# Column attention: PSUM split three and three between scores and transposed scores, bank-wise maxima, scores one head further ahead

### Which function is being tuned?

```python
def _L0_xattn_ref(q, k, v):          # b, 256, 512; 8 heads of 32 rows
    qh = q.reshape(b * h, d // h, m)
    kh = k.reshape(b * h, d // h, -1)
    vh = v.reshape(b * h, c // h, -1)
    qk = jnp.einsum('bdm,bdn->bmn', qh, kh) * scale
    sm = jax.nn.softmax(qk, axis=-1)
    ret = jnp.einsum('bmn,bcn->bcm', sm, vh)
    return ret.reshape(b, c, m)
...
x = x + jnp.tanh(g_xattn[0]) * _L0_xattn_ref(_layernorm(x, axis=-1), ctx_2048, ctx_2048)
```

### Which lines change?

`ps_s` goes from four banks to a ring of three, `ps_st` from two banks to a ring of three. One reduction covers one bank of 512 columns instead of two banks. The scores run one head further ahead: during the four steps of tile t, PE makes heads 1, 2 and 3 of tile t+1 and head 0 of tile t+2, and the reductions, the maxima transfers and the reciprocals are reordered to fit. In a step, `values` now comes last, and the evacuation moves from the end of step 0 into step 1.

```diff
@@ -146,10 +146,10 @@
     STACK = 3 * ROWS
     NT = D // P
     QUAD = 4
+    RING = 3
     QUADS = TILES // QUAD
     NORM_STEPS = RSQRT_STEPS + 1
     SCALE = float(np.float32(1.0) / np.sqrt(np.float32(ROWS)))
-    PAIRED = (0, 1, 2, 3)
     x_t = row_major(x_in).rearrange("(t p) d -> p t d", p=P)
     ctx_t = row_major(ctx_in).rearrange("(t p) d -> t p d", p=P)
 
@@ -180,8 +180,8 @@
         denominators = sb("denominators", [P, D])
         recip = sb("recip", [P, D])
         scaled = sb("share", [P, D])
-        ps_s = ctx.enter_context(nc.psum_tensor("ps_s", [P, NT, D], F32))
-        ps_st = [ctx.enter_context(nc.psum_tensor(f"ps_st{n}", [P, D], F32)) for n in range(2)]
+        ps_s = [ctx.enter_context(nc.psum_tensor(f"ps_s{n}", [P, D], F32)) for n in range(RING)]
+        ps_st = [ctx.enter_context(nc.psum_tensor(f"ps_st{n}", [P, D], F32)) for n in range(RING)]
         ps_od = [ctx.enter_context(nc.psum_tensor(f"ps_od{n}", [P, D], F32)) for n in range(2)]
 
         x_loaded = [sem(f"x_loaded{q}") for q in range(QUADS)]
@@ -258,7 +258,7 @@
             def move_max(t, h):
                 if t >= TILES:
                     return
-                sp.wait_ge(reduced, 2 * (HEADS * t + h) + 2)
+                sp.wait_ge(reduced, NT * (HEADS * t + h) + NT)
                 sp.dma_start(q_stack[STACK:STACK + 1, t % 3, h, :].bitcast(F32),
                              maxima[:, h, :].bitcast(F32)).then_inc(max_row[t % 2][h], 16)
 
@@ -274,16 +274,17 @@
             for h in every:
                 move_max(0, h)
             stack_q(1, every)
+            move_max(1, 0)
             for t in range(TILES):
                 load_ctx(t + 3)
                 stack_k(t + 2, every)
-                move_max(t + 1, 0)
+                move_max(t + 1, 1)
                 stack_q(t + 2, every)
-                move_max(t + 1, 1)
+                move_max(t + 1, 2)
                 if t % QUAD == 1:
                     load_x(t // QUAD + 3)
-                move_max(t + 1, 2)
                 move_max(t + 1, 3)
+                move_max(t + 2, 0)
                 if t == TILES - 6:
                     for n in raw:
                         sp.dma_start(raw[n][:], weights[n].rearrange("(k p) n -> p k n", p=P)
@@ -387,7 +388,7 @@
                 wait(act, pv_done, NT * (t - 1))
                 dst = bass.AP(tensor=v_ones[:].tensor, offset=v_ones[:, t % 2].offset,
                               ap=[v_ones[:].ap[0], (4 * ROWS, 2 * NT), (3 * ROWS, 2), (1, ROWS)])
-                nc.scalar.activation(dst, ps_st[n % 2][:].rearrange("p (m o r) -> p m o r", o=2, r=ROWS),
+                nc.scalar.activation(dst, ps_st[n % RING][:].rearrange("p (m o r) -> p m o r", o=2, r=ROWS),
                                      ACT.Copy, scale=c["gates"][:, 0:1]).then_inc(ring_read, 1)
 
             def exps(t, k, h):
@@ -395,7 +396,7 @@
                 act.wait_ge(ring_filled, n + 1)
                 if h == 0:
                     wait(act, pv_done, NT * t + k - 1)
-                nc.scalar.activation(probs[:, k % 2, h, :], ps_st[n % 2][:], ACT.Exp, scale=SCALE
+                nc.scalar.activation(probs[:, k % 2, h, :], ps_st[n % RING][:], ACT.Exp, scale=SCALE
                                      ).then_inc(ring_read, 1)
 
             def evacuate(t, dst, bank):
@@ -419,6 +420,9 @@
             for t in range(TILES):
                 for k in range(NT):
                     exps(t, k, 0)
+                    if k == 1:
+                        evacuate(t - 1, even, 0)
+                        evacuate(t - 1, odd, 1)
                     exps(t, k, 1)
                     if k == 2:
                         norm(t + 3)
@@ -426,9 +430,6 @@
                         q_hi(t + 3)
                     exps(t, k, 2)
                     exps(t, k, 3)
-                    if k == 0:
-                        evacuate(t - 1, even, 0)
-                        evacuate(t - 1, odd, 1)
                     if k == 1:
                         k_hi(t + 3)
                     if k == 2:
@@ -468,9 +469,9 @@
                 n = HEADS * t + h
                 if t >= 1:
                     dve.wait_ge(max_row[(t - 1) % 2][h], max_rows(t - 1))
-                for j in range(2):
-                    dve.wait_ge(s_done, 2 * n + j + 1)
-                    nc.vector.tensor_reduce(maxima[:, h, 2 * j:2 * j + 2], ps_s[:, 2 * j:2 * j + 2, :], AX,
+                for j in range(NT):
+                    dve.wait_ge(s_done, NT * n + j + 1)
+                    nc.vector.tensor_reduce(maxima[:, h, j:j + 1], ps_s[(NT * n + j) % RING][:], AX,
                                             ALU.max).then_inc(reduced, 1)
 
             def reciprocals(t, half):
@@ -489,16 +490,18 @@
                 statistics(t)
             for h in range(HEADS):
                 maxes(0, h)
+            maxes(1, 0)
             for t in range(TILES):
-                maxes(t + 1, 0)
+                maxes(t + 1, 1)
+                reciprocals(t - 2, 1)
+                maxes(t + 1, 2)
                 statistics(t + 2 * QUAD - 1)
                 if t % QUAD == 0:
                     rstd_chain(t // QUAD + 1)
-                maxes(t + 1, 1)
-                maxes(t + 1, 2)
+                maxes(t + 1, 3)
+                maxes(t + 2, 0)
                 reciprocals(t - 1, 0)
-                maxes(t + 1, 3)
-                reciprocals(t - 1, 1)
+            reciprocals(TILES - 2, 1)
             reciprocals(TILES - 1, 0)
             reciprocals(TILES - 1, 1)
 
@@ -509,31 +512,29 @@
                     return
                 n = v_item(t)
                 pe.wait_ge(ctx_loaded[t % 3], 16 * (t // 3 + 1))
-                wait(pe, ring_read, n - 1)
+                wait(pe, ring_read, n - RING + 1)
                 for k in range(NT):
-                    mm = nc.tensor.transpose(ps_st[n % 2][:, P * k:P * k + P], ctx_nat[:, t % 3, P * k:P * k + P],
+                    mm = nc.tensor.transpose(ps_st[n % RING][:, P * k:P * k + P], ctx_nat[:, t % 3, P * k:P * k + P],
                                              c["ident"][:])
                 mm.then_inc(ring_filled, 1)
 
             def scores(t, h, j):
                 if t >= TILES:
                     return
-                n = HEADS * t + h
+                n = HEADS * NT * t + NT * h + j
                 if h == 0 and j == 0:
                     pe.wait_ge(stacked[t % 3], stack_full(t))
-                wait(pe, reduced, 2 * n + j - 1)
+                wait(pe, reduced, n - RING + 1)
                 q = q_stack[0:STACK, t % 3, h, :].rearrange("r (p j) -> r j p", j=NT)
-                for k in (2 * j, 2 * j + 1):
-                    mm = nc.tensor.matmul(ps_s[:, k, :], q[:, k, :], k_stack[0:STACK, t % 3, h, :],
-                                          start=True, stop=True)
-                mm.then_inc(s_done, 1)
+                nc.tensor.matmul(ps_s[n % RING][:], q[:, j, :], k_stack[0:STACK, t % 3, h, :],
+                                 start=True, stop=True).then_inc(s_done, 1)
 
             def scores_t(t, k, h):
                 n = item(t, k, h)
                 if k == 0:
                     pe.wait_ge(max_row[t % 2][h], max_rows(t))
-                pe.wait_ge(ring_read, n - 1)
-                nc.tensor.matmul(ps_st[n % 2][:], k_stack[:, t % 3, h, P * k:P * k + P], q_stack[:, t % 3, h, :],
+                wait(pe, ring_read, n - RING + 1)
+                nc.tensor.matmul(ps_st[n % RING][:], k_stack[:, t % 3, h, P * k:P * k + P], q_stack[:, t % 3, h, :],
                                  start=True, stop=True).then_inc(ring_filled, 1)
 
             def values(t, k):
@@ -542,7 +543,7 @@
                 pe.wait_ge(ring_read, item(t, k, HEADS - 1) + 1)
                 if k == 0:
                     wait(pe, evacuated, 2 * t)
-                for h in PAIRED:
+                for h in range(HEADS):
                     col = 2 * ROWS * (h // 2)
                     mm = nc.tensor.matmul(ps_od[h % 2][col:col + 2 * ROWS, :], v_ones[:, t % 2, k, h, :],
                                           probs[:, k % 2, h, :], start=(k == 0), stop=(k == NT - 1))
@@ -551,22 +552,27 @@
             pe.wait_ge(preset, 2)
             v_transpose(0)
             for h in range(HEADS):
-                scores(0, h, 0)
-                scores(0, h, 1)
+                for j in range(NT):
+                    scores(0, h, j)
+            for j in range(NT):
+                scores(1, 0, j)
             for t in range(TILES):
                 for k in range(NT):
-                    scores(t + 1, k, 0)
+                    ahead = (t + 1, k + 1) if k + 1 < HEADS else (t + 2, 0)
+                    scores(*ahead, 0)
                     scores_t(t, k, 0)
-                    scores(t + 1, k, 1)
+                    scores(*ahead, 1)
                     scores_t(t, k, 1)
+                    scores(*ahead, 2)
+                    scores_t(t, k, 2)
+                    scores_t(t, k, 3)
+                    if k == 2:
```

(6 more changed lines are left out.)

### What did one profiled run look like?

The page is one execution under the profiler, slowest core; times in us unless marked ns, Lnnn a source line. Parts: engine busy times, 40 slices in busy tenths (PEclk is TensorE's granted clock), DMA queues, the critical chain, the costliest instruction groups (busy, mean ns, idle before and its releaser), DMA issues. The chain is left out here.

```text
span 2013.9 us, 26787 instructions
## 1 busy us (share of the span) xinstructions
PE 1822.7 (91%) x9064; PEld 1350.2 (67%) x9064; DVE 1343.9 (67%) x2310; ACT 755.4 (38%) x1406; POOL 621.1 (31%) x544
## 2 busy tenths in 40 slices
PE   3999999999995899999999832999999999999996
PEld 1444444444442788988988731788888878888885
DVE  4677777777673788888888755666555555555553
ACT  2666666666663222222222210333333323232321
POOL 3344444444442000000000000324344434434342
PEclk9999999999998899999999955999999999999998
DMA  5455555544641101111011130324353333344232
GB/s 162 126 133 136 144 142 132 138 121 121 162 101 36 35 36 63 35 59 62 31 62 63 34 123 21 105 84 120 93 155 115 105 111 99 128 124 117 93 99 27
DMA packets 122994, 194.05 MB, mean 96 GB/s; under 512 B 34184, under 2 KB 34184, under 8 KB 122896
## 3 DMA queue, kind: packets, MB, share of 16 engines
q1 hardware_dynamic: 100880, 146.62, 24.7%
q0 software_dynamic: 13312, 29.38, 6.5%
q10 hardware_dynamic: 8704, 16.78, 2.2%
HBM read 104.36 MB, written 25.17 MB: 64 GB/s over the span
## 5 line engine op out<-in xcount | busy, mean ns | idle before, releaser
L473 DVE TENSOR_REDUCE maxima<-ps_s 128x2 fp32r<-128x1024 f32 x256 | 301.4, 1219 | 152.1 <-PE ps_s L527 152.1
L398 ACT ACTIVATE probs<-ps_st 128x512 f32<-128x512 f32 x512 | 286.0, 601 | 212.9 <-PE ps_st L536 201.7
L1444 POOL TENSOR_TENSOR w_lo<-w_raw,w_hi 128x512 fp32r<-128x512 f32 x128 | 222.8, 1741 | 427.5 <-ACT w_hi L1437 427.4
L547 PE MATMUL ps_od<-probs,v_ones 128*64 128x512 f32 x1024 | 250.1, 607 | 12.1 <-ACT odd L407 11.2
L1652 DVE CAST hidden_hi<-hidden 128x512 fp32r<-128x512 f32 x128 | 56.8, 444 | 304.2 <-ACT hidden L1602 155.3
L1602 ACT ACTIVATE hidden<-ps_h 128x512 f32<-128x512 f32 x128 | 76.6, 599 | 462.2 <-PE ps_h L1725 462.2
L1451 DVE TENSOR_TENSOR w_lo<-w_raw,w_hi 128x512 fp32r<-128x512 f32 x128 | 217.0, 1696 | 0.0
L1725 PE MATMUL ps_h<-rows_t_hi,w_hi 128*128 128x512 f32 x512 | 206.1, 403 | 4.7 <-issue 3.3
L536 PE MATMUL ps_st<-q_stack,k_stack 97*128 97x512 f32 x512 | 205.8, 443 | 4.6 <-ACT probs L398 2.2
L1725 PE MATMUL ps_h<-rows_t_lo,w_hi 128*128 128x512 f32 x512 | 203.8, 398 | 0.0
L1725 PE MATMUL ps_h<-rows_t_hi,w_lo 128*128 128x512 f32 x512 | 203.4, 397 | 0.0
(11 more groups left out here) (235 smaller groups left out, 3464.7 us busy)
## 6 DMA issues: line engine op xcount, KB each, us to landing
w_raw<-in_L_ffn_W SPq DMA_DIRECT2D x64, 1024.0 KB, 7.3
k_stack<-k_nat SPq DMA_DIRECT2D x128, 128.0 KB, 2.5
q_stack<-q_nat SPq DMA_DIRECT2D x128, 128.0 KB, 2.9
x_res<-in_x SPq DMA_DIRECT2D x8, 1024.0 KB, 5.6
ctx_nat<-in_ctx SPq DMA_DIRECT2D x32, 256.0 KB, 3.0
k_stack<-k_nat SPq DMA_DIRECT2D x128, 64.0 KB, 2.2
q_stack<-q_nat SPq DMA_DIRECT2D x128, 64.0 KB, 2.7
mem_raw<-in_ctx SPq DMA_DIRECT2D x16, 512.0 KB, 3.6
```

The source lines that it names most:

```text
L398: nc.scalar.activation(probs[:, k % 2, h, :], ps_st[n % 2][:], ACT.Exp, scale=SCALE).then_inc(ring_read, 1)
L473: nc.vector.tensor_reduce(maxima[:, h, 2 * j:2 * j + 2], ps_s[:, 2 * j:2 * j + 2, :], AX, ALU.max).then_inc(reduced, 1)
L547: mm = nc.tensor.matmul(ps_od[h % 2][col:col + 2 * ROWS, :], v_ones[:, t % 2, k, h, :], probs[:, k % 2, h, :], start=(k == 0), stop=(k == ...
L1444: self.nc.gpsimd.tensor_tensor(self.w1[1][:, r], self.raw(t)[0], self.w1[0][:, r], ALU.subtract).then_inc(self.w1_lo_done, 1)
```

### How long did it take before?

| | |
|---|---|
| median of three runs | 2018.44 us (2016.87 to 2023.13) |
| the profiled execution, its span | 2015.7 us, 2013.9 us |
| granted TensorE clock, whole span | 0.963 |
| stretch 302 to 590 us (column attention, steady) | 288.00 us, granted clock 1.00 |
| busy there: PE, DVE, ACT, POOL | 272.94, 213.69, 188.96, 128.28 us |
| stretch 590 to 640 us | PE busy 38.44 of 50.00 us, granted clock 0.98 |
| stretch 640 us to the end | 1373.90 us, granted clock 0.95 |

### Did it help?

New time over old: 0.9977, so close to no change.

| | before | after |
|---|---|---|
| median | 2018.29 us (20 runs) | 2013.93 us (20 runs) |
| ratio to the kernel before | | 0.9977, 95% interval 0.9968 to 0.9986 |
| span of the profiled execution | 2013.9 us | 2012.1 us |
| steady tile of column attention, mean of 25 | 18.30 us | 18.20 us |
| smallest and largest of those 25 | 18.05, 18.56 us | 17.63, 19.10 us |

The kernel is 4.4 us faster, a gain of 0.23%, where 19 us were forecast. A tile is measured from one context load to the next, from the third load of the kernel on. The stage of column attention ends 3.7 us earlier.

The account below looks back on a forecast made before the run. A loop through SyncE's queue was to bind: 0.5, 2.6, 0.6, 11.4 and 2.5 sum to 17.6 us a tile. A gain of 0.65 us over about 30 tiles gives 19 us: 1999 us, range 1982 to 2014.

Parts of the forecast that it names:

- PE sets the tile: Column attention before the change: PE sets the 18.30 us tile, with 1.95 us of values in each of four steps.
- some matmuls wait for a transposed bank: Eight score matmuls take 2.6 us, some waiting because only two transposed banks exist; the change removes most of those waits.
- PE alone would need about 16 us a tile: After the change, with most bank waits gone, PE by itself was estimated to need about 16 us a tile.
- a loop through SyncE's queue: Expected to bind: each tile's stacking waits for reductions of scores the previous stacking released, via the maxima transfer; 17.6 us.
- The size of that loop: Sum of 0.5 until VectorE starts, 2.6 reductions, 0.6 maxima issue, 11.4 context load to last stacking, 2.5 landing: 17.6 us.
- its last term: Last stacking transfer's issue until PE starts: 2.2 us in the quiet start, 2.5 us taken under load.
- The other terms: Start of VectorE 0.5 us, four reductions 2.6, maxima transfer's issue 0.6, context load to last stacking transfer 11.4.
- The forecast's gain of 0.65 us a tile: Column attention: each tile gains 0.65 us rather than more than 2; about 30 tiles give 19 us.
- the way to a loss: Transfers land 0.5 us later, queue hesitates every time, VectorE's reductions start late: 18.5 us a tile, 2024 us; slower 0.08.
- VectorE behind other work: Part of the slower case: VectorE's reductions start behind other work; no separate size given.
- The total was forecast to stay near 15.5 us a tile: VectorE: reductions grow from 1.22 us for two banks to 0.65 us for one; total stays near 15.5 us.

### Why was the prediction wrong?

The main cause of the small gain: the change lowered the undisturbed tile of column attention from 18.30 to 17.63 us, but its new order made PE wait in 12 of 27 tiles for the stacking, the 16 transfers that copy the split queries and keys into `q_stack` and `k_stack`, and the mean came out at 18.20 us. Putting a single transfer, the one that carries the maxima of the head made ahead, behind the next key stacking brought the kernel to 1994.01 us, 22 us under the kernel before (ratio 0.9886). Making in each step the scores of tile t+1's own head again, without the shift by one head, and leaving the rest of the change, brought 1998.38 us (0.9907).

In the profiled executions, with that transfer moved, the last values of column attention start at 608.38 us instead of 626.03, 17.65 us earlier. Of these, 11.5 us are the matmuls' twelve waits for the stacking, all gone, and 3.1 us are the step after the longest of them, which ran at a granted clock of 0.53. The other 3 us were not traced to a cause.

Point by point:

- **That PE sets the tile and some matmuls wait for a transposed bank: held in kind.** Values cost 1.95 us a step before and after. With that transfer moved and the transposed banks put back to two, the kernel took 2130.42 us, 136 us more than with three. So in the order with values last the third bank is needed. The order before had values between the second and third transposed product, and its tile took 18.30 us with two banks: from 60 to 560 us its weight loads for transposed products waited 17.1 us for ScalarE's exponentials, against 63.5 us in the run with two banks and values last. How much of the step from 18.30 to 17.63 us comes from the third bank, the new order and the maxima by the bank, each alone, was not tried.
- **That PE alone would need about 16 us a tile: wrong.** The undisturbed tile is 17.63 us, and it is PE's. One step of the kernel after, on PE (timeline; start us, us, engine, line, operation):

```profile
302.58 0.63 PE L529 MATMUL ps_s<-k_stack,q_stack 96*128 96x512 f32 x1
303.05 0.41 PE L537 MATMUL ps_st<-q_stack,k_stack 97*128 97x512 f32 x1
303.29 0.39 PE L529 MATMUL ps_s<-k_stack,q_stack 96*128 96x512 f32 x1
303.52 0.40 PE L537 MATMUL ps_st<-q_stack,k_stack 97*128 97x512 f32 x1
303.76 0.40 PE L529 MATMUL ps_s<-k_stack,q_stack 96*128 96x512 f32 x1
304.00 0.71 PE L537 MATMUL ps_st<-q_stack,k_stack 97*128 97x512 f32 x2
304.54 0.40 PE L529 MATMUL ps_s<-k_stack,q_stack 96*128 96x512 f32 x1
304.87 1.94 PE L548 MATMUL ps_od<-probs,v_ones 128*64 128x512 f32 x8
...
306.75 0.62 PE L529 MATMUL ps_s<-k_stack,q_stack 96*128 96x512 f32 x1
```

  Score matmuls follow each other every 0.24 us, but the first after values holds PE for 0.47 and the last before values for 0.33. The step is 4.17 us. From values to values the four steps are 4.49 (with the evacuation), 4.90 (with the transposes), 4.09 and 4.15, in sum 17.63. The estimate of 16 us came with no terms of its own. The rows show what it would have had to hold: the switches into and out of values, and the two longer steps.
- **That a loop through SyncE's queue would bind: right in kind.** It made PE wait in eleven tiles of 25. The stacking waits for the maxima transfer, which waits for reductions of scores that the previous stacking released. The place of that one transfer in the queue was worth about 18 us, by the ratios to the kernel before of 0.9977 and 0.9886.
- **The size of that loop, 17.6 us, is the step that failed, by its last term: the 2.5 us from the last stacking transfer's issue to PE's start.** It took 2.2 to 4.3 us, 3.4 in the mean of the eleven tiles (of 25) in which PE waited. The forecast had it from the quiet start of the kernel, 2.18 us; in the steady stretch before, the same group of transfers had a median of 2.8 us and a maximum of 4.7 us from issue to landing. The other terms held: context load to last stacking transfer 11.4 forecast, 10.9 to 12.6 measured; from PE's first score matmul to the next context load 3.7 forecast, 3.81 in 24 of 25 tiles. In the eleven tiles the loop took 17.9 to 19.1 us; in the others it was hidden behind PE's own work. The forecast's gain of 0.65 us a tile is also a little under its own difference, 18.30 less 17.6.
- **That its mean could be used at all: wrong in form.** The tile is the later of two arrivals, PE at 17.63 us and the loop. An early landing gains nothing and a late one costs in full, so a mean of the loop's terms comes out too low. Of 25 tiles nine took 17.63 to 17.65 us. That this is the 17.6 us of the forecast is chance: it is PE's own time, which the forecast had at 16. In the eleven tiles with a wait for the stacking, nine took 18.6 to 19.1 us and two 17.88 and 18.21. The forecast named later landings and a slower queue as the way to a loss, at 18.5 us in every tile; it happened in nine of 25.
- **A smaller cause that the forecast had only in passing: VectorE behind other work.** Four of the 25 tiles took 18.09 to 18.41 us without a wait for the stacking. In each of them VectorE runs the small operations of the rstd chain, which come in every fourth tile, and PE's fourth score matmul of a step waits for the bank that VectorE frees late. The remaining tile took 18.00 us.
- **VectorE: the reduction nearly right, its total not.** A reduction of one bank takes 684 ns against 650 forecast, and four take 2.48 us in a row. The total was forecast to stay near 15.5 us a tile; from 302 to 590 us VectorE was busy 213.69 us before and 224.26 after, 13.6 and 14.2 us a tile. The forecast's sum used only the four reductions, 2.6 us there against 2.48. The Trainium skill, "VectorE: DVE Perf Modes", section on the trn2 errata, gives 120 cycles plus one for each element from PSUM at 0.96 GHz, by estimate 658 ns for 512 elements and 1192 for 1024; the traces have 684 and 1219 ns, 26 and 27 ns above.

### What carries over to other kernels?

When work is pulled one stage ahead, follow what it makes others wait for, not only what it waits for: here a two-kilobyte transfer of the head made ahead stood in an in-order queue in front of 16 transfers that had nothing to do with it, and took about 18 us of a gain of some 22. Place such a transfer after what the next stage needs first. And where two chains of nearly equal length meet, forecast with the spread of the longer one under load (its median and maximum from the steady stretch), never with its quiet value.

### What did the runs show of the hardware?

- **A transfer's time to land varied twofold.** From the last of 16 SBUF-to-SBUF transfers' issue to PE's start it took 2.2 to 4.3 us in those tiles of the changed kernel in which PE waited for it. Where the queue issued the 16 faster, the last one landed later: in nine of those eleven tiles of 25, context load to PE's start took 14.8 to 15.3 us in sum, with 11.0 to 11.3 us of issue followed by 3.8 to 4.3 us, and 12.3 to 12.6 by 2.2 to 2.6. The small maxima transfers landed in 2.0 us in the median, 5.6 at most (302 to 590 us). The Trainium skill, "DMA: Bandwidth & Descriptors", section "Anatomy of one DMA — SWDGE (gpsimd) path", gives for a transfer issued from GpSimd a fixed cost of about 2.0 us, setup and completion. The median of these transfers of SyncE's queue is the same number, and the spread above it was here what counted. Which other traffic makes a landing late was not tried.
- **Some waits of PE were followed by the lower clock and so cost more than themselves.** TensorE's clock has two levels, 2.4 and 1.2 GHz, which the view shows as 1.00 and 0.50; a stretch with both lies between. In the changed kernel a wait of 1.83 us was followed by a step at 0.53, 3.1 us longer than its like. With the shift undone, PE waited 1.22 us for a maxima row; the eight matmuls of values that came soon after took 3.60 us instead of 1.94, the tile's granted clock was 0.92, and it took 20.73 us instead of 17.6. With two transposed banks, waits of PE for ScalarE came in every tile, and 12 of 27 tiles, single and in groups of three, ran at 0.86 to 0.93 and took 21.4 to 24.3 us where their neighbours at 1.00 took 20.87. Yet in the changed kernel waits of 1.18 and 1.39 us were not followed by a lower clock, so the length of the one wait did not decide it; that the waits caused the fall is read from the order in time and was not tried by itself. The Trainium skill, "TensorE: Matmul & The Clock Gate", section "A second HAM failure mode: psum-queue depth-cycling", describes a bf16 kernel whose PE idles briefly between groups of matmuls as it cycles through PSUM and whose clock goes back and forth; the run with two banks, in float32, agrees.
- **Switching between the score matmuls and those of values costs PE about 0.3 us a step**, 0.47 instead of 0.24 us after them and 0.33 before them.
